# A two-layer graph network: a half-size last group, PSUM operands, and SyncE fetching a tile of every tenth group

**Profiler page.** One profiled execution on the slowest core, in us unless ns is written; L12 is line 12 of the kernel. 1 busy time (PEld: TensorE's weight loads), 2 busy tenths in 40 slices (PEclk: granted clock), 3 DMA queues, 4 the chain that ended last, 5 costly groups with the idle time before them and its releaser, 6 DMA issues.

```text
span 2109.6 us, 44351 instructions
## 1 busy us (share of the span) xinstructions
PE 1705.4 (81%) x14357; PEld 1338.4 (63%) x14357; DVE 1261.1 (60%) x1982; ACT 959.1 (45%) x2107; POOL 1548.6 (73%) x1629
## 2 busy tenths in 40 slices
PE   5578787788877888879888888899879987878787
PEld 4466666666765666667666767666566655555554
DVE  6658776777686676786676777443233333333457
ACT  2256565555555555655555556433233222222323
POOL 6777777777777777777777777777777777777760
PEclk9789899999999999999999999999999999999988
DMA  7546556555655556666666756777657666666675
GB/s 224 179 132 201 181 188 198 166 184 181 208 188 176 180 179 215 199 202 205 207 195 201 236 192 202 224 204 220 197 150 205 185 188 187 160 174 170 174 172 140
DMA packets 386876, 399.16 MB, mean 189 GB/s; under 512 B 180158, under 2 KB 321082, under 8 KB 386002
## 3 DMA queue, kind: packets, MB, share of 16 engines
q1 hardware_dynamic: 318386, 209.33, 34.6%
q0 software_dynamic: 52128, 107.71, 19.1%
q10 hardware_dynamic: 16128, 79.21, 9.6%
HBM read 306.55 MB, written 89.55 MB: 188 GB/s over the span
## 4 chain that ended last, share of the span: by engine, by line
POOL 52%; issue 19%; PE 14%; DVE 11%; DMA 2%; DVEq 0%; ACT 0%; SPq 0%; ACTq 0%; POOLq 0%
POOL xg L774 52%; PE psD L1647 4%; DVE lr L1265 4%; PE psC L1581 3%; PE psM L1524 3%; DVE lr L1263 2%; PE psT L1514 2%; DMA xg<-x_plus_be,src_all 1%; DVE acc L1279 1%; PE psC L1647 1%; DVE hot L1082 1%; DVE parts_r L1116 1%; DMA ea<-in_edge_attr 1%; POOL lr L807 1%; PE psT L1536 1%
## 5 line engine op out<-in xcount | busy, mean ns | idle before, releaser
L774 POOL DMA_INDIRECT xg<-x_plus_be,src_all x1555 | 1483.9, 954 | 474.4 <-issue 471.0
L1524 PE MATMUL psM<-WeT,eaT 128*128 128x128 f32 x3232 | 482.8, 297 | 150.5 <-DVE xg L1245 146.5
L1524 PEld LDWEIGHTS psM<-WeT,eaT 128*128 128x128 f32 x3232 | 436.2, 208 | 184.9 <-issue 161.1
L888 ACT CAST cb_r<-psC 128x392 f16<-128x392 f32 x784 | 356.6, 494 | 245.0 <-PE psC L1581 240.7
L1581 PE MATMUL psC<-lr 128*128 128x196 f16 x3136 | 365.4, 255 | 122.8 <-DVE lr L1265 119.9
L1245 DVE TENSOR_TENSOR xg<-psM,xg 128x512 f32<-128x512 f32 x391 | 251.5, 683 | 337.8 <-DMA xg<-x_plus_be,src_all 337.3
L858 ACT COPY eaT<-psT 128x512 f32<-128x512 f32 x404 | 237.2, 587 | 334.2 <-PE psT L1514 325.9
L1581 PEld LDWEIGHTS psC<-lr 128*128 128x128 f16 x3136 | 274.7, 102 | 169.4 <-DVE lr L1265 157.1
L1265 DVE TENSOR_TENSOR lr<-psI,keyd 128x3136 f16<-128x3136 f16 x196 | 348.7, 1779 | 0.0
L869 ACT ACTIVATE xg<-xg 128x512 f32<-128x512 f32 x404 | 253.0, 635 | 152.2 <-DVE xg L1245 125.9
L1224 DVE TENSOR_TENSOR acc<-acc,psT 128x64 f32 x202 | 44.8, 222 | 442.0 <-PE psT L1545 432.2
(11 more groups left out here) (179 smaller groups left out, 847.4 us busy)
## 6 DMA issues: line engine op xcount, KB each, us to landing
ea<-in_edge_attr SPq DMA_DIRECT2D x202, 512.0 KB
counts<-cb_r ACTq DMA_DIRECT2D x98, 784.0 KB
pn<-counts SPq DMA_DIRECT2D x108, 512.0 KB
fetched<-x_plus_be SPq DMA_DIRECT2D x1664, 0.5 KB
xg<-x_plus_be,src_all POOLq DMA_INDIRECT x1555
pn<-counts SPq DMA_DIRECT2D x72, 256.0 KB
pn<-in_x SPq DMA_DIRECT2D x2, 1536.0 KB, 13.4
x_plus_be<-pn SPq DMA_DIRECT2D x2, 1536.0 KB
```

The costliest lines, as they stand in the source:

```text
L774: pool.indirect_dma_start(rows_[:, j, :], None, table, bass.IndirectOffsetOnAxis(ap=index[:, j:j + 1], axis=0)).then_inc(signal, 16)
L888: nc.scalar.copy(to, psC[q % 2][:, 0:2 * KEYS].rearrange("p (b t d) -> p b t d", b=2, d=BD)).then_inc(c_ev, 1)
L1524: ins = nc.tensor.matmul(psM[h][:, j * D:(j + 1) * D], eaT[h][:, j, :], WeT[:, :], start=True, stop=True)
```

**Starting point.**

| what | before |
|---|---|
| median of 3 runs | 2105.41 us (2103.76 to 2105.94) |
| the profiled execution's own time | 2111.32 us |
| its span | 2109.6 us |
| TensorE, VectorE, ScalarE, GpSimd busy | 81%, 60%, 45%, 73% of the span |
| chain of work that ended last | GpSimd 52%, issue 19%, TensorE 14%, VectorE 11%, DMA 2% |
| DMA | mean 189 GB/s |

**Task.**

```python
msg = jax.nn.relu(x[src] + edge_attr @ We.T + be)
aggr = jax.ops.segment_sum(msg, dst, num_segments=N)
h = (1.0 + eps) * x + aggr
h = (h @ W1.T + b1 - bn_rm) * rsqrt(bn_rv + BN_EPS) * bn_g + bn_b
h = jax.nn.relu(h) @ W2.T + b2
x2 = layernorm(x + relu(layernorm(h) * ln_g + ln_b + x))
out = layernorm(x2 + segment_sum(x2[src] @ W, dst, N) + x2 @ W_self)
```

**Change tried.** The last group has four tiles instead of eight and covers the last 512 edges, with a mask of its own. The groups with a tile fetched by SyncE are every tenth from 21 to 191; their row numbers are read sixteen at a time, and fifteen rows are issued in each of nine steps before the group. The window gathers stand after group 3 instead of after group 2. Three iotas are moved ahead of the first gather. The copies of the window records' slow plane move from VectorE (13) to ScalarE (4, at group 4). The low bits of dst for the edge records, and ln_g and ln_b, are held in PSUM and read from there by VectorE.

```diff
-WIN_AFTER = 3
+WIN_AFTER = 4
-ROW_TURN = 14
-ROW_FIRST = 25
-ROW_BATCH = 8
+ROW_TURN = 10
+ROW_FIRST = 21
+ROW_BATCH = 16
...
     def gathered(self, g):
-        return J - (g in self.row_groups)
+        return JH if g == self.G - 1 else J - (g in self.row_groups)
...
+        lows = [(psC[0][:, 0:512].bitcast(I32), 0, 512), (psC[1][:, 0:512].bitcast(I32), 512, 1024),
+                (psN[:, 0:512].bitcast(I32), 1024, 1536), (psI[:, 226:354].bitcast(I32), 1536, ROWE)]
+        ln_gain, ln_shift = psI[:, 384:384 + D], psI[:, 226:226 + D]
...
+        def tiles(g):
+            return JH if g == G - 1 else J
...
+                if g == G - 1:
+                    sp.dma_start(ea_sb[b][:, 0:JH, :].rearrange("p j d -> p (j d)"),
+                                 ea[E - LE:E, :].rearrange("(p j) d -> p (j d)", j=JH)).then_inc(s_ea[b], 16)
...
             pool.iota(iota_b[:, :], [[1, NB]], base=0, channel_multiplier=0,
                       allow_small_or_imprecise_dtypes=True).then_inc(s_ioc, 1)
+            pool.iota(binid[:, :], [[P, BT]], ...
+            pool.iota(iota_l[:, :], [[1, P]], ...
+            pool.iota(iota_r[:, :], [[1, KEYS]], ...
...
             def constants():
-                pool.iota(binid[:, :], [[P, BT]], ...
-                pool.iota(iota_l[:, :], [[1, P]], ...
-                pool.iota(iota_r[:, :], [[1, KEYS]], ...
...
+                pool.memset(keepl[:, :], 1.0).then_inc(s_ioc, 1)
+                pool.affine_select(out=keepl[:, :], in_=keepl[:, :], compare_op=ALU.is_ge, fill=0.0, base=-DUPL, ...
...
+                if g == 4:
+                    act.wait_ge(w_g, 16 * BT)
+                    for i in range(0, BT, 4):
+                        nc.scalar.copy(slow[:, i:i + m, :] ...
...
-                for i in range(BT):
-                    nc.vector.tensor_copy(slow[:, i, :].rearrange("p (k e) -> p k e", k=WB),
-                                          wr[:, i, :, 0, :]).then_inc(w_key, 1)
...
-            nc.vector.tensor_scalar(t2_i, dr_i, BD - 1, None, ALU.bitwise_and).then_inc(e_pl, 1)
+            for low, a, b in lows:
+                nc.vector.tensor_scalar(low, dr_i[:, a:b], BD - 1, None, ALU.bitwise_and).then_inc(e_pl, 1)
...
                     link(nc.vector.tensor_mul(part(z, c), part(z, c),
-                                              rows[0:r, 1, :].unsqueeze(1).broadcast_to([r, n_, D])))
+                                              ln_gain[0:r, :].unsqueeze(1).broadcast_to([r, n_, D])))
...
-                if g + 1 < G:
+                if g + 1 < G and parts_of(g + 1) > 1:
                     transposes(g + 1, 1)
```

More of the change, by code:

```diff
@@ L19 @@
 GE = P * J
+LE = P * JH
 W = 64
@@ L240, in program @@
     DUP = G * GE - E
+    DUPL = (G - 1) * GE + LE - E
+    assert DUPL >= 0
     NPAD = 13 * WW
@@ L336, in program @@
         keep1 = sb("keep1", [P, J])
+        keepl = sb("keepl", [P, JH])
+        keepl1 = sb("keepl1", [P, JH])
         relm = sb("relm", [P, 2, J])
@@ L380, in program @@
         psC = [ps(f"psC{b}") for b in range(2)]
+        lows = [(psC[0][:, 0:512].bitcast(I32), 0, 512), (psC[1][:, 0:512].bitcast(I32), 512, 1024),
+                (psN[:, 0:512].bitcast(I32), 1024, 1536), (psI[:, 226:354].bitcast(I32), 1536, ROWE)]
+        assert ROWE == 1664 and W + P // 2 + KEYS // 2 == 226
+        KEYED = 1 + 2 * len(lows)
+        ln_gain, ln_shift = psI[:, 384:384 + D], psI[:, 226:226 + D]
         s_const = sem("s_const")
+        w_slow = sem("w_slow")
         s_cw = sem("s_cw")
@@ L482, in attrs, with parts_of @@
             return ea[bass.ds(off, GE), :].rearrange("(p j) d -> p (j d)", j=J)
-        def offset(g):
-            return min(g * GE, E - GE)
+        def tiles(g):
+            return JH if g == G - 1 else J
+        def parts_of(g):
+            return tiles(g) // JH
         def later(value):
@@ L515, in arrived @@
         def arrived(k):
-            return 16 * (k // 2 + 1) + 16 * (k == NCH - 1)
+            return 16 * (k // 2 + 1) + 32 * (k == NCH - 1)
         SMALL = 2 + 2 + 6 + 3
         NCH = -(-G // IDX)
-        PREP = 7 + 4 * 3
+        PREP = 8 + 4 * 3
+        HALVES = H * G - 1
         CHECKS = C + 7
@@ L581, in indices @@
                     last = place(G - 1)
-                    sp.dma_start(src_all[:, last, :], edges(src, E - GE)).then_inc(d_src[k % 2], 16)
-                    sp.dma_start(dst_all[:, last, :], edges(dst, E - GE)).then_inc(d_dst[k % 2], 16)
+                    for h in range(H):
+                        at = slice(h * JH, (h + 1) * JH)
+                        sp.dma_start(src_all[:, last, at], src[E - LE:E].rearrange("(p j) -> p j", j=JH)
+                                     ).then_inc(d_src[k % 2], 16)
+                        sp.dma_start(dst_all[:, last, at], dst[E - LE:E].rearrange("(p j) -> p j", j=JH)
+                                     ).then_inc(d_dst[k % 2], 16)
             def attributes(g):
@@ L588, in attributes @@
                 b = g % 2
-                sp.dma_start(ea_sb[b][:, :, :].rearrange("p j d -> p (j d)"), attrs(offset(g))).then_inc(s_ea[b], 16)
+                if g == G - 1:
+                    sp.dma_start(ea_sb[b][:, 0:JH, :].rearrange("p j d -> p (j d)"),
+                                 ea[E - LE:E, :].rearrange("(p j) d -> p (j d)", j=JH)).then_inc(s_ea[b], 16)
+                else:
+                    sp.dma_start(ea_sb[b][:, :, :].rearrange("p j d -> p (j d)"), attrs(g * GE)).then_inc(s_ea[b], 16)
             indices(0)
@@ L594, in _ @@
                          allow_slow_non_contiguous=True).then_inc(e_bs, 16)
-            sp.dma_start(bases[0:1, G - 1:G], dst[E - GE:E - GE + 1].rearrange("(o e) -> o e", o=1)).then_inc(e_bs, 16)
+            sp.dma_start(bases[0:1, G - 1:G], dst[E - LE:E - LE + 1].rearrange("(o e) -> o e", o=1)).then_inc(e_bs, 16)
             Q = 96
@@ L608, in _ @@
             indices(1)
-            sp.wait_ge(e_pl, 3)
+            sp.wait_ge(e_pl, KEYED)
             sp.wait_ge(e_cp, 2)
@@ L723, in slabs @@
                     store_slab(k, s)
-            sp.wait_ge(s_T, 2 * G)
+            sp.wait_ge(s_T, HALVES)
             slabs(0)
@@ L770, in _, with gather @@
                       allow_small_or_imprecise_dtypes=True).then_inc(s_ioc, 1)
-            def gather(table, index, rows_, signal, tiles=J):
-                for j in range(tiles):
+            pool.iota(binid[:, :], [[P, BT]], base=0, channel_multiplier=1,
+                      allow_small_or_imprecise_dtypes=True).then_inc(s_ioc, 1)
+            pool.iota(iota_l[:, :], [[1, P]], base=0, channel_multiplier=0,
+                      allow_small_or_imprecise_dtypes=True).then_inc(s_ioc, 1)
+            pool.iota(iota_r[:, :], [[1, KEYS]], base=1, channel_multiplier=0,
+                      allow_small_or_imprecise_dtypes=True).then_inc(s_ioc, 1)
+            def gather(table, index, rows_, signal, n=J):
+                for j in range(n):
                     pool.indirect_dma_start(rows_[:, j, :], None, table,
@@ L787, in constants @@
             def constants():
[L788 to L793, removed]
                 pool.memset(keep[:, :], 1.0).then_inc(s_ioc, 1)
@@ L797, in constants @@
                                    pattern=[[1, J]], channel_multiplier=J).then_inc(s_ioc, 1)
+                pool.memset(keepl[:, :], 1.0).then_inc(s_ioc, 1)
+                pool.wait_ge(s_ioc, 10)
+                pool.affine_select(out=keepl[:, :], in_=keepl[:, :], compare_op=ALU.is_ge, fill=0.0, base=-DUPL,
+                                   pattern=[[1, JH]], channel_multiplier=JH).then_inc(s_ioc, 1)
             for g in range(G):
@@ L937, in _ @@
             attributes(0, 1)
-            act.wait_ge(e_pl, 5)
+            act.wait_ge(e_pl, KEYED + 2)
             nc.scalar.copy(rec[:, :, 0, :], t1_i.rearrange("p (k e) -> p k e", k=RB)).then_inc(e_cp, 1)
@@ L969, in _ @@
                     stage(0, c, k)
-                if g < G:
+                if g < G and parts_of(g) > 1:
                     relu(g, 1)
@@ L979, in _ @@
                     nc.scalar.activation(bn_t[:, 1:2], bn_t[:, 0:1], ACT.Sqrt).then_inc(s_bn, 1)
+                if g == 4:
+                    act.wait_ge(w_g, 16 * BT)
+                    for i in range(0, BT, 4):
+                        m = min(BT, i + 4) - i
+                        nc.scalar.copy(slow[:, i:i + m, :].rearrange("p i (k e) -> p i k e", k=WB),
+                                       wv[:, i:i + m, :].rearrange("p i (k s e) -> p i k s e", k=WB, s=3)[:, :, :, 0, :]
+                                       ).then_inc(w_slow, 1)
                 if g == CSTART - 2:
@@ L1078, in one_hot @@
                     dve.wait_ge(s_seg, g - 1)
-                where = rel[:, place(g), :]
+                n = tiles(g)
+                where = rel[:, place(g), 0:n]
                 if g == G - 1:
-                    where = masked(where, s_mask)
-                nc.vector.tensor_tensor(hot[g % 2][:, :, :], where.unsqueeze(2).broadcast_to([P, J, W]),
```

(59 more changed lines are left out.)

**Estimate beforehand.** The prediction took GpSimd's gather queue, 1.259 us a gather, to bound the kernel. Its terms, 6.3 + 3.5 + 5 - 1 = 13.8 us, took 2105.4 to 2091.6 us; it predicted 2091.5 us, range 2086 to 2102.

**Outcome.** New time over old: 0.9935, so faster.

| what | before | after |
|---|---|---|
| median | 2105.43 us (4 runs, 2103.76 to 2105.94) | 2091.38 us (4 runs, 2089.58 to 2093.30) |
| ratio | | 0.9935, 95% interval 0.9921 to 0.9949 |
| profiled execution's own time, its span | 2111.32, 2109.6 us | 2093.30, 2091.6 us |
| GpSimd's gathers from x + be | 1,555 | 1,546 |

The change makes the kernel 14.05 us faster. In a second set of runs on one chip it took 2090.58 us against 2106.03 us, a ratio of 0.9926 (0.9907 to 0.9945).

The account below looks back on a forecast made before the run.

Parts of the forecast that it names:

- The gathers set the pace, so a gather less is 1.259 us less.: Before the last gather: GpSimd's gather queue paces the kernel at 1.259 us a gather; TensorE, VectorE and ScalarE wait for it.
- Five gathers less in the middle, 6.3 us.: Middle of the kernel: groups with a SyncE-fetched tile rise from 13 to 18; the five gathers removed count whole, 6.3 us.
- Window gathers after group 3, 5 us.: Start: group 3's eight gathers, 10 us, fill GpSimd's 5.69 us idle before the window gathers; gain 5 us, 0.7 us allowed off.
- SyncE costs 1 us.: SyncE's steps: fifteen rows take 8.3 us of about 10 us; ea and pieces sometimes late, TensorE can catch up; 1 us lost.
- The feared 0.15 us a step: Strongest opposing case: SyncE has no time left in 162 fetching steps, losing 24 us, kernel 2116 us; slower given chance 0.07.
- Four gathers less at the end, 3.5 us.: End: the short last group brings the last gather 5.0 us forward; node chain and dense products run there too, so 3.5 us.
- The moved copies and the PSUM operands relieve VectorE, which does not set the pace.: VectorE: moved copies and PSUM operands relieve it, but it does not set the pace; no term in the sum.
- The two large terms: The gains forecast for five fewer gathers in the middle, 6.3 us, and for the filled GpSimd idle at the start, 5 us.

**Why the prediction was right, and the step that was not.**

The kernel went from 2105.43 to 2091.38 us. The main cause is GpSimd's queue of gathers, which sets the pace from the start to 2,020 us and was shortened in two places: five gathers fewer in the middle, and a wait of 5.69 us near the start filled with other gathers. With SyncE fetching a tile of 13 groups again instead of 18, the kernel took 0.9960 of the time before instead of 0.9926 to 0.9935. With the window gathers put back after group 2 alone, it took 0.9955. With both and the full last group put back, it took 2104.96 us where the change took 2090.58 us on the same chip.

- "The gathers set the pace, so a gather less is 1.259 us less." Right in the middle of the span. GpSimd's idle that ends by anything but issue was 3.4 us before and 4.6 us after. The Trainium skill, in Perfetto Trace Analysis under DMA Instruction — SWDGE (GPSIMD), says that a gather's slice ends when its descriptors are written, not when its data has landed. The trace agrees: the changed kernel's gather that starts at 2019.80 us is booked with 0.95 us, and the chain of waits follows its data for 5.32 us. The Trainium skill, in Perfetto Trace Analysis under DMA Optimizations, says that where writing descriptors is the bottleneck it may help to balance DMAs over the engines that can issue them. The runs agree: SyncE's five more tiles were worth 5 to 7 us.
- "Five gathers less in the middle, 6.3 us." Right: 5 to 7 us came back when they were undone, with an uncertainty of 4 to 5 us.
- "Window gathers after group 3, 5 us." Right within the same uncertainty: 4 to 6 us came back. The idle of 5.69 us is gone because eight gathers that wait for nothing stand in front of the wait for idx, the row indices of the edge records, which VectorE finishes at 43.5 us, a little later than before (42.75 us). With the window gathers put back the idle was 8.96 us, so their new place may be worth more than the 5 us; the hole's size depends on how fast the first gathers went.
- "SyncE costs 1 us." Not visible, and small at most. Fifteen rows took a median of 7.7 us of issue, somewhat under the 8.3 us estimated. TensorE's waits for ea rose from 11.7 to 23.5 us, and those for pieces of counts from 4.3 to 16.2 us. With eight block DMAs instead of 128 single rows for each tile the waits for ea fell back to 11.0 us, but the kernel came to 0.9925, against 0.9926 to 0.9935. The waits are made good because something else is later still: VectorE waited 240.2 us in all for gathered rows (337.3 us before), so that a product a little late holds up nothing. The feared 0.15 us a step did not come.
- "Four gathers less at the end, 3.5 us." This is the step that failed: it took too much of the 5.0 us. With a full last group the kernel took 2090.62 us against the change's 2090.58 us on the same chip, and 0.9914 on another chip. The gathers do end 5 us sooner, but over nine traces the time from the last gather to the last sum rose from 12.2 us with eight tiles to 15.4 us with four. So 3.2 us are given back and about 1.8 us left, which the runs can't tell from nothing. In the traces the last addition of the product waits its turn behind the node chain in VectorE's order; that this order is the cause was not tested by moving it. The prediction named this chain and still counted 3.5 us.
- "The moved copies and the PSUM operands relieve VectorE, which does not set the pace." That they change nothing at the end of the kernel is right as far as the runs tell: with all else undone the kernel took 0.9990, with an interval from 0.9977 to 1.0002, so up to 4.8 us are not ruled out. That the PSUM operands relieve VectorE is wrong for the low bits of dst, which took 2.9 us before and 4.2 us after. The multiplications by ln_g took 0.70 us before and 0.69 us after, at 128x512.

The sum came out right (13.8 us forecast, 14.05 us measured) with about half of the 3.5 us for the short last group not there. The two large terms measured 5 to 7 and 4 to 6 us, each uncertain by 4 to 5 us, so that the total is met this closely by luck in part. What stays open is how the remaining 1 to 5 us divide between the short last group, the PSUM operands and copies, and chance.

**What to carry to other kernels.**

When one engine's queue goes on without a pause, count what stands in that queue. Here five gathers of 1.25 us taken out of the middle were worth 5 to 7 us, because the other engines had slack. A wait in such a queue can be filled by putting work that waits for nothing in front of it. At the end of the span the rule stops: there the saved time is worth only what the next chain in line, here VectorE's order by the traces, lets through.

**What the runs showed of the hardware.**

- SyncE's queue was filled almost to the step (8.19 us of issue in a step of 9.0 us from one load to the next). TensorE's waits for its loads grew by 24 us (11.7 to 23.5 us and 4.3 to 16.2 us), of which nothing was seen at the end.
- SyncE needs about 0.5 us of its queue for a DMA of a single 512-byte row at a register's address (median 7.7 us for fifteen), against 1.25 us for a gather of 128 rows on GpSimd.
- The same kernel's gathers summed to 1471.4 us in one execution and 1467.9 us in another, whose spans were 2091.6 and 2084.9 us. One profile alone can't place an effect of 4 us in this kernel. The stretch from the last gather to the last sum differed by 1 to 2 us among kernels with the same last group, and its 3.2 us of difference show only in the means.
